# Cross-attention and mixture-of-experts kernel: the stretch before the steady loop is rebuilt, with group 0 in two half-width pipelines

## The chip, the core and the metric

The kernel runs on one core of a Trainium2 chip. The metric is the device time of one execution in microseconds, 160.6 us before the change (median of three runs). The engines are named as in the profile: PE (TensorE, matrix products), DVE (VectorE), ACT (ScalarE), POOL (GpSimd) and SP (which here only issues transfers). All eight PSUM banks (GU0 to GU2, Y, BQ, BK, BT, BV) are in use.

## What is computed

Sixteen sequences of 128 tokens with 128 features pass through a gated two-way cross-attention with a context of 120 tokens, and then through a top-2 mixture of 16 experts plus a shared expert.

```python
x = x + xattn(layernorm(x), ctx)
#   scores  = softmax(Qc Ks^T) ; char2sub = scores Vs ; scores2 = softmax(Qs Kc^T) ; sub2char = interp(scores2 Vc)
#   gate = sigmoid([char2sub, sub2char] Wg + bg) ; gate * char2sub + (1 - gate) * sub2char
x = x + ffn(layernorm(x))
#   router = sigmoid(x gate_w + gate_b) ; top 2 experts, their values normalised to sum 1
#   mlp(x) = (silu(x wg) * (x wu)) wd ; x + shared_mlp(x) + sum_k value_k * expert_k(x)
```

## The kernel before, in words

The 16 sequences are worked in eight groups of two (GB = 2, NG = 8, N = 256 columns). Each group goes through the same steps, each of them a function on every engine that takes part:

- The **front**: `transpose_ctx`, `char_keys`, `ctx_queries`, `transpose_x` and `scores` on PE, with `ctx_split`, `xt_apply`, `xT_copy`, `keys` on ACT and `ctx_rest`, `keys`, `row_max` on DVE. ACT takes the exponentials (`exps`), DVE divides by their sums (`normalise`).
- The **mixing**: `probs_t` and `mix_tokens` on PE (copied out by `pt_copy`, `z_split` on ACT and `z_rest` on DVE), then `mix(g, b)`, six matmuls for each half b of a group; ACT takes a tanh of it (`gate`), DVE multiplies (`mix`, `mix_base`), POOL sums (`mix_sum`).
- The **second layernorm**: `ln2_stats` on DVE, `ln2` on POOL, `h_apply` on ACT; `transpose_h` on PE; `ht_rest` on DVE makes the low part of the transposed tokens.
- The **experts**: `gate_up(f, c)` for c = 0 (shared) to 8 on PE, six matmuls each, three for c = 0, into the three GU banks in turn; ACT applies `silu`, DVE `up_mul`. Before chunk c + 3 can be written, `up_mul` of chunk c must have read its bank. The router (`logits`, `router_top`, `router_index`, `one_hot`, `sigmoids`, `weights`) makes a row of expert weights that PE transposes (`weights_t`), ACT copies (`weights_copy`) and SP sends through HBM (`weight_rows`: wT to w_rows, then w_rows to wbs on 64 partitions, twice). POOL multiplies it in (`weigh`), and PE takes `down(f, c)`.

Matmuls are split into a high and a low part, so three matmuls make one product (`split3`). The low parts of the expert weights are made in the kernel, by `ffn_hi` on ACT and `ffn_lo` on DVE.

What follows what is written out by hand: one list of calls per engine, and each engine runs its list strictly in order, with semaphores between the lists. There is a prologue, then a loop over t in which `gate_up(t)` is the backbone and the front of group t + 3, the mixing of t + 2, the second layernorm of t + 1 and `down(t - 2)` are set into it at fixed places. Before the loop the prologue runs the fronts of groups 0 to 2 and the mixing of 0 and 1. The front, mixing and router steps of every group share fixed banks (BK, BV, BT, BQ), and GU0 to GU2 and Y stand nearly empty until `gate_up(0, 0)`. Here and there PE runs products of a zero tile, `keep_warm(n, bank)`: 11 calls' worth at the start (WARM_UP) and 25 in eight places of the prologue.

The lines that the profile names most: L782 `keep_warm`, L776 to L778 `split3`, L838 `probs_t`, L877 `transpose_h`, L931 `down`, L630 `up_mul`, L416 `silu`, L374 `exps`, L563 `mix_base`, L650 `ffn_lo`, L209 and L214 `weight_rows`, L313 `weigh`.

## Time and profile before

| | |
|---|---|
| time, median of three runs (lowest, highest) | 160.6 us (160.28, 160.78) |
| time of the profiled execution | 160.83 us |
| its span, first to last instruction | 159.0 us |
| PE busy | 147.9 us, 93% |
| DVE, ACT, POOL busy | 112.5, 101.6, 79.7 us |

The span is 1.83 us shorter than the execution's own time, and the execution is 0.23 us above the median. Times in the trace count from the span's start. A matmul with plain f32 operands leaves two records, one with the split parts leaves one. A PE that is busy is not at its peak, since matmuls overlap, so the distance from start to start is the better price of one.

### The profile page before, as it was taken

What the parts mean: (1) busy time and instruction counts of PE and PEld (TensorE: products, weight loads), DVE (VectorE), ACT (ScalarE), POOL (GpSimd) and SP (SyncE); (2) the same over time, 40 slices, a digit from 0 to 9 for tenths busy, and PEclk for the clock granted to TensorE, in tenths of its full rate; (3) what the DMA queues carried; (4) which work ended last, traced back from release to release, by engine and by line L of the source; (5) the groups of instructions that cost most, each with busy time, mean ns of one, the idle gap of its engine ahead of it and who ended that gap; (6) DMA issues with size and microseconds to landing.
All of it is one profiled execution on the core that took longest, in us unless ns stands there. A gap on an engine that the chain in (4) does not pass through costs nothing.

```text
span 159.0 us, 3663 instructions
## 1 busy us (share of the span) xinstructions
PE 147.9 (93%) x1210; PEld 143.4 (90%) x1210; DVE 112.5 (71%) x410; ACT 101.6 (64%) x281; POOL 79.7 (50%) x141
## 2 busy tenths in 40 slices
PE   7998979569799899999999999999999999999993
PEld 7988979458699899999999989999999999999992
DVE  6358779796886888758775788568857676855381
ACT  3178677637789889648863895478739547925200
POOL 3340534218600399149513970399039717988080
PEclk9999999999999999999999999999999999999999
DMA  5799900000290074007500570039005802914802
GB/s 155 218 344 237 217 20 0 2 4 0 70 198 4 6 165 101 4 4 169 128 4 2 138 165 4 0 87 207 12 0 130 177 0 68 213 26 113 188 4 66
DMA packets 10413, 14.51 MB, mean 91 GB/s; under 512 B 1243, under 2 KB 8859, under 8 KB 9371
## 3 DMA queue, kind: packets, MB, share of 16 engines
q1 hardware_dynamic: 10107, 13.89, 37.2%
q10 hardware_dynamic: 288, 0.39, 0.9%
q8 instruction: 10, 0.16, 0.4%
q14 instruction: 8, 0.07, 0.1%
HBM read 13.10 MB, written 1.18 MB: 90 GB/s over the span
## 4 chain that ended last, share of the span: by engine, by line
PE 76%; ACT 9%; DVE 7%; POOL 3%; issue 3%; POOLq 0%; DVEq 0%; ACTq 0%
PE Y L931 18%; PE GU L776 9%; PE GU L778 9%; PE GU L777 9%; PE GU L782 3%; PE BQ L887 3%; PE BQ L931 3%; PE BT L827 2%; PE BK L776 2%; PE BT L828 2%; PE BQ L839 2%; PE BQ L846 2%; PE BQ L848 1%; PE BK L778 1%; PE BK L777 1%
## 5 line engine op out<-in xcount | busy, mean ns | idle before, releaser
L313 POOL TENSOR_TENSOR hid<-wbs,mul 128x256 f32<-128x256 f32 x60 | 42.7, 749 | 5.3 <-PE Y L931 4.9
L630 DVE TENSOR_TENSOR mul<-GU,sil 128x256 f32<-128x256 f32 x64 | 26.7, 421 | 16.6 <-ACT sil L416 16.1
L416 ACT ACTIVATE sil<-GU 128x256 f32<-128x256 f32 (+1 forms) x72 | 26.4, 381 | 6.2 <-PE GU L778 6.0
L931 PE MATMUL Y<-wd,hid 128*128 128x128 f32 x252 | 29.9, 275 | 0.0
L931 PEld LDWEIGHTS Y<-wd,hid 128*128 128x128 f32 x252 | 29.0, 192 | 0.0
L301 POOL TENSOR_TENSOR x<-s2c,xc 128x256 f32<-128x256 f32 x8 | 5.9, 732 | 32.3 <-DVE xc L563 32.3
L776 PE MATMUL GU<-hT_hi,wg_hi 128*128 128x256 f32 x64 | 19.6, 306 | 1.0 <-DVE mul L630 1.0
L778 PE MATMUL GU<-hT_hi,wu_lo 128*128 128x256 f32 x64 | 18.1, 283 | 0.0
L776 PE MATMUL GU<-hT_hi,wu_hi 128*128 128x256 f32 x64 | 18.1, 282 | 0.0
L778 PE MATMUL GU<-hT_hi,wg_lo 128*128 128x256 f32 x64 | 18.0, 281 | 0.0
L777 PE MATMUL GU<-hT_lo,wg_hi 128*128 128x256 f32 x64 | 18.0, 281 | 0.0
L777 PE MATMUL GU<-hT_lo,wu_hi 128*128 128x256 f32 x64 | 18.0, 281 | 0.0
L776 PEld LDWEIGHTS GU<-hT_hi,wg_hi 128*128 128x128 f32 x64 | 12.1, 189 | 1.3 <-DVE mul L630 1.2
L282 POOL TENSOR_TENSOR rs<-ve,halfc 128x2 f32<-128x2 f32 x8 | 5.7, 707 | 14.5 <-DVE ve L575 14.5
L777 PEld LDWEIGHTS GU<-hT_lo,wg_hi 128*128 128x128 f32 x64 | 12.2, 190 | 0.0
L777 PEld LDWEIGHTS GU<-hT_lo,wu_hi 128*128 128x128 f32 x64 | 12.1, 189 | 0.0
L776 PEld LDWEIGHTS GU<-hT_hi,wu_hi 128*128 128x128 f32 x64 | 12.0, 188 | 0.0
L778 PEld LDWEIGHTS GU<-hT_hi,wg_lo 128*128 128x128 f32 x64 | 12.0, 188 | 0.0
L778 PEld LDWEIGHTS GU<-hT_hi,wu_lo 128*128 128x128 f32 x64 | 12.0, 187 | 0.0
L270 POOL TENSOR_TENSOR ve<-mv,epsc 128x2 f32<-128x2 f32 (+1 forms) x5 | 1.5, 298 | 20.1 <-DVE mv L518 20.1
L374 ACT ACTIVATE prob<-BT,nmx 128x120 f32<-128x120 f32 (+1 forms) x32 | 11.2, 367 | 0.2
L380 ACT ACTIVATE pT<-BQ 128x512 f32<-128x512 f32 x8 | 4.8, 596 | 9.2 <-PE BQ L839 9.2
(180 smaller groups left out, 407.4 us busy)
## 6 DMA issues: line engine op xcount, KB each, us to landing
wbs<-w_rows SPq DMA_DIRECT2D x16, 512.0 KB, 5.6
out<-yout SPq DMA_DIRECT2D x8, 128.0 KB, 6.0
x_all<-x SPq DMA_DIRECT2D x4, 128.0 KB, 5.7
wg<-wg_in SPq DMA_DIRECT2D x1, 512.0 KB, 7.4
wu<-wu_in SPq DMA_DIRECT2D x1, 512.0 KB, 8.4
x_all<-x SPq DMA_DIRECT2D x1, 512.0 KB, 8.8
wd<-wd_in SPq DMA_DIRECT2D x1, 512.0 KB, 6.6
c_all<-ctx_in SPq DMA_DIRECT2D x4, 120.0 KB, 5.7
```

What stands on the lines that cost most here:

```text
L282: tt(rs2[:], ve2[:], halfc[:, 0:GB], ALU.pow).then_inc(s_rs2, 1)
L301: tt(x2[:, g % 2, :, :], s2c[:], xc[:], ALU.add).then_inc(s_x2, 1)
L313: tt(hid[:, f % 2, c - 1, :], wbs[:, f % 2, c - 1, :], mul[:, f % 2, c - 1, :], ALU.mult)\
L374: fn(prob[:, b, side, 0:k], BT[:, (2 * b + side) * 128:(2 * b + side) * 128 + k], ACT.Exp, bias=nmx[:, b, side:side + 1], scale=SCALE, acc ...
L380: fn(pT[:].rearrange("p b s n -> p (b s n)"), BQ[:], ACT.Copy).then_inc(s_pte, 1)
L416: fn(sil[0:p, c % GR, :], GU[c % GR][0:p, 0:N], ACT.Silu).then_inc(s_sil, 1)
L630: tt(mul[:, f % 2, c - 1, :], GU[c % GR][:, N:2 * N], sil[:, c % GR, :], ALU.mult).then_inc(s_mul, 1)
L776: mm(dst, w_hi, r_hi, start=first, stop=False, skip_group_check=True)
L777: mm(dst, w_hi, r_lo, start=False, stop=False, skip_group_check=True)
L778: return mm(dst, w_lo, r_hi, start=False, stop=True, skip_group_check=True)
L782: mm(bank[:, 0:128], warm_up[:], warm_up[:], start=True, stop=True)
L931: last = mm(out_bank(f)[:, b * 128:(b + 1) * 128], src[:, b * 128:(b + 1) * 128], wd[:, c, :], start=(c == 0 and b == 0), stop=(c == NF - ...
```

## The change

The same products are computed. What is changed is the order of the calls up to t = 3, the banks, and the width of some steps of group 0:

- Banks become tables by group (`TC`, `TX`, `G1`, ...): the first groups use GU0 to GU2 and Y, which the experts don't need yet.
- Group 0 goes from scores to second layernorm in two halves, one sequence each: `row_max_half`, `exps_half`, `normalise_half`, `probs_t_half`, `mix_tokens_half`, `z_split_half`, `mix_base_half`, `ln2_stats_half`. Its sum x2 (`mix_sum_half`) moves from POOL to DVE, and its normalised tokens (`h_half`) from ACT to DVE.
- The loop is unrolled for t = 0 to 2 and written in another order. Before `gate_up(0, 0)` stand the fronts of groups 0 to 3 and part of that of 4, and the mixing of 0 and 1 with the first half of that of 2. `down(0, ...)` is taken among `gate_up(1, ...)` and `gate_up(2, ...)`, one step of t earlier than before. From t = 3 the loop stands as it was, `down` included.
- WARM_UP is 9 instead of 11, and 11 `keep_warm` matmuls remain in the prologue instead of 25.
- `cst` is loaded by SP, and x of group 0 by ACT behind the first weights; x of group 2 comes ahead of the bias rows, the last x and ctx ahead of `wu`.

The core of the diff:

```diff
-    WARM_UP = 11
+    WARM_UP = 9
...
+        def banks(first, then):
+            return list(first) + [then] * (NG - len(first))
+
+        TC = banks([Y, GU[1], GU[1]], BK)
+        TX = banks([Y, BT, GU[1]], BV)
+        G1 = banks([BT, BQ, BV], BT)
+        G2 = banks([GU[2], GU[2], GU[2]], BK)
+        S_HALF, PT_HALF, Z_HALF = [GU[0], Y], [GU[2], BQ], [GU[0], Y]
+        SC = banks([None, BT, GU[2]], BT)
+        PT = banks([None, GU[1]], BQ)
+        ZB = banks([None, Y, BV], BQ)
+        MX = [banks([BQ, Y, BQ], BV), banks([GU[0], GU[2], Y], BK)]
+        TH = banks([GU[1], BK], BV)
+        LG = banks([Y, BV], BQ)
+        TW = banks([BK, BQ], BT)
...
-            load_x(0, 0, GB)
+            sp.dma_start(cst[:], const_in[:, 0:256]).then_inc(s_cst, 16)
...
+            load_x(2, 2 * GB, 3 * GB)
             sp.dma_start(brow[:], bias_row.partition_broadcast(128)).then_inc(s_brow, 16)
-            load_x(2, 2 * GB, 3 * GB)
             load_ctx(2, 2 * GB, 3 * GB)
...
+            sp.dma_start(wsh[:], wsh_in[:, 0:128]).then_inc(s_ffn[2], 16)
+            sp.dma_start(wg[:], wg_in).then_inc(s_ffn[0], 16)
+            load_x(4, 4 * GB, B)
+            load_ctx(4, 4 * GB, B)
+            sp.dma_start(wu[:], wu_in).then_inc(s_ffn[1], 16)
...
+            def rstd_half(b):
+                pool.wait_ge(s_ve2, b + 1)
+                tt(rs2[:, b:b + 1], ve2[:, b:b + 1], halfc[:, b:b + 1], ALU.pow).then_inc(s_rs2, 1)
...
+            def normalise_half(b):
+                dve.wait_ge(s_e, 2 * (b + 1))
+                nc.vector.reciprocal(rinv[:, b, :], rsum[:, b, :]).then_inc(s_ri, 1)
+                dve.wait_ge(s_ri, b + 1)
+                tt(probn[:, b, :, :], prob[:, b, :, :], rinv[:, b, :].unsqueeze(2).broadcast_to([128, 2, 128]),
+                   ALU.mult).then_inc(s_pn, 1)
 
...
+            def mix_base_half(b):
+                dve.wait_ge(s_mixed[b], 1)
+                dve.wait_ge(s_xb, 1)
+                tt(xc[:, b, :], c2s[:, b, :], xb[:, b, :], ALU.add).then_inc(s_xc, 1)
+
+            def mix_sum_half(b):
+                dve.wait_ge(s_xc, b + 1)
+                dve.wait_ge(s_mixed[b], 2)
+                tt(x2[:, 0, b, :], s2c[:, b, :], xc[:, b, :], ALU.add).then_inc(s_x20, 1)
 
...
+            def h_half(b):
+                dve.wait_ge(s_rs2, b + 1)
+                nc.vector.tensor_scalar(h[:, 0, b, :], x2[:, 0, b, :], mv2[:, b, 0:1], rs2[:, b:b + 1],
+                                        ALU.subtract, ALU.mult).then_inc(s_h0, 1)
+
...
+            z_rest_half(1)
+            ctx_rest(3)
+            row_max(2)
+            normalise(1)
+            mix(0, 0)
+            ffn_lo(0, 1)
+            mix_base_half(0)
+            keys(3)
+            mix_sum_half(0)
+            mix(0, 1)
+            ln2_stats_half(0)
+            mix_base_half(1)
+            normalise(2)
+            z_rest(1)
+            dve.wait_ge(s_hi[2], 1)
+            tt(wsh_lo[:], wsh[:], wsh_hi[:].bitcast(fp32), ALU.subtract).then_inc(s_wshl, 1)
+            mix_sum_half(1)
+            h_half(0)
+            ln2_stats_half(1)
+            ctx_rest(4)
+            mix(1, 0)
+            h_half(1)
+            ffn_lo(1, 0)
             ffn_lo(0, 0)
-            z_rest(0)
-            ctx_rest(2)
-            ln1_stats(3, 4)
-            normalise(1)
-            ffn_lo(1, 0)
-            mix(0, 1)
-            mix(0, 0)
-            mix_base(0)
...
+            xT_copy(3)
+            gate(1, 0)
+            pt_copy(2)
+            gate(1, 1)
+            xt_apply(4)
+            ht_hi(0)
+            ht_copy(0)
+            z_split(2)
+            silus(0, 0, 3)
+            router_exp(0)
+            exps(3)
+            silu(0, 3)
+            gate(2, 0)
+            gate(2, 1)
+            silu(0, 4)
+            weights_copy(0)
+            keys(4)
+            silu(0, 5)
+            xT_copy(4)
+            h_apply(1)
+            silu(0, 6)
+            ht_hi(1)
+            ht_copy(1)
+            silu(0, 7)
...
-            transpose_ctx(2)
-            keep_warm(2, Y)
-            mix_tokens(0)
-            keep_warm(6, Y)
+            transpose_ctx(3)
+            pe.wait_ge(s_wvr, 4)
+            char_keys(2)
+            pe.wait_ge(s_e, 4)
+            mix_tokens_half(1)
+            pe.wait_ge(s_clo, 3)
+            transpose_x(2)
+            pe.wait_ge(s_gd, 3)
+            keep_warm(2, GU[2])
+            scores(2)
             pe.wait_ge(s_wvs, 2)
+            pe.wait_ge(s_pte, 2)
+            mix(0, 0)
+            pe.wait_ge(s_zlo, 1)
             mix(0, 1)
-            mix(0, 0)
-            char_keys(2)
+            pe.wait_ge(s_clo, 4)
+            ctx_queries(3)
+            pe.wait_ge(s_e, 8)
+            char_keys(3)
+            pe.wait_ge(s_xT, 3)
             probs_t(1)
-            keep_warm(2, Y)
-            ctx_queries(2)
-            transpose_x(2)
+            pe.wait_ge(s_zlo, 2)
+            keep_warm(5, Y)
             mix_tokens(1)
-            transpose_ctx(3)
-            keep_warm(3, Y)
-            scores(2)
-            keep_warm(2, Y)
+            pe.wait_ge(s_ga, 3)
+            transpose_x(3)
+            pe.wait_ge(s_gd, 4)
+            transpose_ctx(4)
+            pe.wait_ge(s_mixed[0], 2)
+            probs_t(2)
+            pe.wait_ge(s_zlo, 3)
+            mix(1, 0)
+            pe.wait_ge(s_e, 12)
+            mix(1, 1)
+            pe.wait_ge(s_ga, 4)
+            scores(3)
+            pe.wait_ge(s_pte, 3)
             transpose_h(0)
-            keep_warm(2, Y)
+            pe.wait_ge(s_xT, 4)
+            mix_tokens(2)
+            pe.wait_ge(s_clo, 5)
+            ctx_queries(4)
+            pe.wait_ge(s_mixed[1], 2)
+            gate_up(0, 0)
+            pe.wait_ge(s_mixed[0], 4)
             pe.wait_ge(s_ffn[3], 16)
             logits(0)
-            mix(1, 1)
-            mix(1, 0)
-
-            for t in range(NG):
+            pe.wait_ge(s_htlo, 1)
+            gate_up(0, 1)
+            pe.wait_ge(s_mixed[1], 4)
+            gate_up(0, 2)
+            gate_up(0, 3)
+            gate_up(0, 4)
+            pe.wait_ge(s_zlo, 4)
+            transpose_x(4)
+            gate_up(0, 5)
+            pe.wait_ge(s_pte, 4)
+            mix(2, 0)
+            pe.wait_ge(s_lg, 1)
+            mix(2, 1)
+            pe.wait_ge(s_gd, 5)
+            weights_t(0)
+            pe.wait_ge(s_e, 16)
+            char_keys(4)
+            gate_up(0, 6)
+            gate_up(0, 7)
+            gate_up(0, 8)
+            pe.wait_ge(s_wT, 1)
+            transpose_h(1)
+            pe.wait_ge(s_mixed[0], 6)
+            probs_t(3)
+            pe.wait_ge(s_ga, 5)
+            scores(4)
+            pe.wait_ge(s_xT, 5)
+            logits(1)
```

Two places show how instructions move. The first is PE's list around the first expert chunk. Before the change it reads (wsh marks `gate_up(0, 0)`, L782 the zero tile, probn `probs_t(2)`, hT with gate_w `logits(0)`):

```order
L782 MATMUL Y<-warm_up 128x128 x2
L877 MATMUL BV<-cst,h 128x128 x2
L782 MATMUL Y<-warm_up 128x128 x2
L887 MATMUL BQ<-gate_w,hT 128x16 x2
...
L776 MATMUL GU<-hT_hi,wsh_hi 128x256
L777 MATMUL GU<-hT_lo,wsh_hi 128x256
L778 MATMUL GU<-hT_hi,wsh_lo 128x256
L776 MATMUL BT<-c_hi,at_hi 128x256
L777 MATMUL BT<-c_lo,at_hi 128x256
L778 MATMUL BT<-c_hi,at_lo 128x256
L838 MATMUL BQ<-cst,probn 128x128
```

In the change the same place of PE's list, from the scores of group 3 on:

```order
L1079 MATMUL BT<-gk,xT 128x120
L1080 MATMUL BT<-xT,gk 128x128
L1139 MATMUL GU<-cst,h 128x128 x2
L1118 MATMUL BV<-pT,c_all 128x128 x2
L1120 MATMUL BV<-pT,xt 128x128 x2
...
L1047 MATMUL GU<-hT_hi,wsh_hi 128x256
L1048 MATMUL GU<-hT_lo,wsh_hi 128x256
L1049 MATMUL GU<-hT_hi,wsh_lo 128x256
L1145 MATMUL Y<-gate_w,hT 128x16 x2
L1047 MATMUL GU<-hT_hi,wg_hi 128x256
L1048 MATMUL GU<-hT_lo,wg_hi 128x256
```

The zero products around `transpose_h(0)` are gone, real work of groups 2 to 4 stands there, and the expert chunks follow the first one with only the router's product between them, where before the change `probs_t(2)` and the rest of two groups' work came first.

The second place is ACT's list through the first expert group, in the change (ez is `router_exp(0)`, prob `exps(3)`, gt `gate(2, 0)` and `gate(2, 1)`):

```order
L490 ACT_TABLE_LOAD
L490 ACTIVATE sil<-GU 64x256
L490 ACTIVATE sil<-GU 128x256 x2
L479 ACT_TABLE_LOAD
L479 ACTIVATE ez<-top 128x4
...
L490 ACT_TABLE_LOAD
L490 ACTIVATE sil<-GU 128x256
L457 ACTIVATE gt<-BQ 128x128
L457 ACTIVATE gt<-Y 128x128
L490 ACTIVATE sil<-GU 128x256
```

Before the change it reads, from the first load on:

```order
L416 ACT_TABLE_LOAD
L416 ACTIVATE sil<-GU 64x256
L364 ACTIVATE xT<-BV 128x256
L411 ACTIVATE wT<-BT 16x256
L416 ACTIVATE sil<-GU 128x256
...
L416 ACTIVATE sil<-GU 128x256
L374 ACT_TABLE_LOAD
L374 ACTIVATE prob,rsum<-BT,nmx 128x120
```

The number of table loads is 16 in both lists, but a pair of them now lies between the third and the fourth `silu` of group 0, where before the change the first pair lay behind the seventh.

## Rows read from the trace of the kernel before

**Rows 1.** The page, parts 1 and 2: PE's busy time; PE busy and granted clock by slice.

```profile
PE 147.9 (93%) x1210; PEld 143.4 (90%) x1210; DVE 112.5 (71%) x410; ACT 101.6 (64%) x281; POOL 79.7 (50%) x141
...
PE   7998979569799899999999999999999999999993
...
PEclk9999999999999999999999999999999999999999
```

**Rows 2.** Busy time by stage: stage, its us, then PE, PEld, DVE, ACT, POOL.

```profile
0.00:7.85 7.85, 6.82 (x37) 6.81 (x37) 3.70 (x12) 1.96 (x4) 2.89 (x16) 1.00 0.65 187
7.85:21.85 14.00, 12.28 (x98) 11.34 (x97) 9.99 (x34) 11.21 (x36) 4.05 (x10) 1.00 0.93 233
21.85:33.59 11.74, 9.90 (x81) 9.37 (x81) 10.38 (x43) 7.33 (x28) 4.36 (x9) 1.00 0.00 1
33.59:38.70 5.11, 3.48 (x30) 3.01 (x28) 4.51 (x26) 2.19 (x5) 2.98 (x5) 1.00 0.01 3
38.70:49.42 10.72, 9.62 (x79) 9.19 (x77) 7.16 (x29) 9.19 (x29) 3.79 (x7) 1.00 0.43 99
49.42:62.68 13.26, 12.63 (x105) 12.12 (x104) 11.53 (x44) 11.80 (x34) 8.32 (x14) 1.00 0.38 83
62.68:79.26 16.58, 16.45 (x141) 16.15 (x140) 12.28 (x45) 12.04 (x34) 9.41 (x15) 1.00 0.32 73
```

**Rows 3.** Waits of PE, 0 to 62 us: who waited for whom, us, times, longest.

```profile
PE BQ L838 <- DVE probn L544: 1.5, 1, 1.5
PE BV L877 <- ACT h L395: 1.3, 1, 1.3
PE GU L782 <- DVE warm_up L652: 1.0, 1, 1.0
PE GU L776 <- DVE mul L630: 1.0, 1, 1.0
PE BK L776 <- DVE c_lo L524: 0.8, 1, 0.8
```

**Rows 4.** Timeline of PE: start, us, line, op, records; the stages' first instructions among them.

```profile
1.03 5.06 PE L782 MATMUL GU<-warm_up 128*128 128x128 f32 x22 [1.03 <-DVE warm_up L652]
5.89 0.85 PE L941 MATMUL GU<-meanm,aw 128*128 128x1 f32 x4
...
13.94 1.50 PE L782 MATMUL Y<-warm_up 128*128 128x128 f32 x12
...
33.59 0.28 PE L776 MATMUL GU<-hT_hi,wsh_hi 128*128 128x256 f32 x1
...
38.70 0.36 PE L776 MATMUL GU<-hT_hi,wg_hi 128*128 128x256 f32 x1
...
79.26 0.28 PE L776 MATMUL GU<-hT_hi,wsh_hi 128*128 128x256 f32 x1
```

**Rows 5.** Timeline of DVE: the same step, `mix_base`, twice.

```profile
24.56 0.77 DVE L563 TENSOR_TENSOR xc<-c2s,xb 128x256 f32<-128x256 f32 x1
...
38.01 0.43 DVE L563 TENSOR_TENSOR xc<-c2s,xb 128x256 f32<-128x256 f32 x1
```

**Rows 6.** Timeline of ACT at the first silu.

```profile
37.89 1.28 ACT L416 ACT_TABLE_LOAD   x1
39.19 0.38 ACT L416 ACTIVATE sil<-GU 64x256 f32<-64x256 f32 x1
```

**Rows 7.** Timeline of SP's queue: group 0's expert weights sent to HBM and back.

```profile
40.12 0.34 SPq L209 DMA_DIRECT2D w_rows<-wT  x1
41.56 1.10 SPq L214 DMA_DIRECT2D wbs<-w_rows  x2
```

**Rows 8.** Landing of the wbs transfers, 0 to 62 us, from issue.

```profile
DMA to landing us min/median/max: 4.6/5.6/6.7
```

**Rows 9.** Timeline of POOL: `weigh(0, 1)` to `weigh(0, 8)`.

```profile
56.96 5.58 POOL L313 TENSOR_TENSOR hid<-wbs,mul 128x256 f32<-128x256 f32 x8
```

More of the change, by code:

```diff
@@ new lines, in _ @@
+            silu(1, 0)
+            z_split(3)
+            h_apply(2)
+            silus(1, 1, 3)
+            ctx_split(5)
+            ht_copy(2)
+            silu(1, 3)
+            ht_hi(2)
+            silu(1, 4)
+            router_exp(1)
+            gate(3, 1)
+            exps(4)
+            gate(3, 0)
+            router_exp(2)
+            silu(1, 5)
+            xt_apply(5)
+            weights_copy(1)
+            silu(1, 6)
+            pt_copy(4)
+            silu(1, 7)
+            keys(5)
@@ L468, in _ @@
+            silu(1, 8)
+            silus(2, 0, 2)
+            h_apply(3)
+            silus(2, 2, 4)
+            z_split(4)
+            xT_copy(5)
+            weights_copy(2)
+            silus(2, 4, 6)
+            xt_apply(6)
+            ctx_split(6)
+            ht_copy(3)
+            ht_hi(3)
+            silu(2, 6)
+            exps(5)
+            for t in range(3, NG):
                 n = t + 3
@@ L715, in _ @@
                                   iota[:].rearrange("p (c h) -> p h c", h=2)).then_inc(s_order, 1)
-            router_top(0)
             router_index(0)
             one_hot(0)
-            ln1_stats(6, NG)
-            normalise(2)
-            mix(1, 1)
-            for t in range(NG):
+            sigmoids(0)
+            keys(4)
+            weights(0)
+            ln2_stats(1)
+            up_muls(0, 3, 5)
+            mix(2, 0)
+            mix(2, 1)
+            up_mul(0, 5)
+            normalise(3)
+            mix_base(2)
+            ln1_stats(5, 6)
+            ht_rest(1)
+            up_muls(0, 6, 8)
+            ln2_stats(2)
+            up_mul(0, 8)
+            up_mul(1, 0)
+            router_top(1)
+            row_max(4)
+            z_rest(3)
+            up_muls(1, 1, 3)
+            ctx_rest(5)
+            up_mul(1, 3)
+            ln1_stats(6, 7)
+            ht_rest(2)
+            up_mul(1, 4)
+            router_index(1)
+            one_hot(1)
+            sigmoids(1)
+            router_top(2)
+            weights(1)
+            normalise(4)
+            mix(3, 1)
+            mix(3, 0)
+            up_mul(1, 5)
+            mix_base(3)
+            sigmoids(2)
+            up_muls(1, 6, 8)
+            router_index(2)
+            one_hot(2)
+            ln2_stats(3)
+            up_mul(1, 8)
+            up_mul(2, 0)
+            weights(2)
+            up_mul(2, 1)
+            ln1_stats(7, NG)
+            up_mul(2, 2)
+            z_rest(4)
+            keys(5)
+            up_mul(2, 3)
+            finish(0)
+            up_mul(2, 4)
+            row_max(5)
+            ctx_rest(6)
+            up_mul(2, 5)
+            ht_rest(3)
+            router_top(3)
+            up_mul(2, 6)
+            router_index(3)
+            one_hot(3)
+            normalise(5)
+            mix(4, 1)
+            for t in range(3, NG):
                 n = t + 3
@@ new lines, in _ @@
+            transpose_h(2)
+            gate_up(1, 3)
+            gate_up(1, 4)
+            pe.wait_ge(s_zlo, 5)
+            logits(2)
+            pe.wait_ge(s_mixed[1], 6)
+            pe.wait_ge(s_ffn[4], 32)
+            down(0, 0)
+            down(0, 1)
+            pe.wait_ge(s_clo, 6)
+            mix(3, 1)
+            pe.wait_ge(s_htlo, 3)
+            mix(3, 0)
+            gate_up(1, 5)
+            gate_up(1, 6)
+            down(0, 2)
+            down(0, 3)
+            gate_up(1, 7)
@@ new lines, in _ @@
+            pe.wait_ge(s_e, 20)
+            char_keys(5)
+            pe.wait_ge(s_lg, 3)
+            weights_t(1)
+            down(0, 4)
+            down(0, 5)
+            pe.wait_ge(s_wT, 2)
+            probs_t(4)
+            gate_up(1, 8)
+            down(0, 6)
+            pe.wait_ge(s_pte, 6)
+            mix_tokens(4)
+            down(0, 7)
+            gate_up(2, 0)
+            gate_up(2, 1)
+            gate_up(2, 2)
+            gate_up(2, 3)
+            pe.wait_ge(s_ga, 6)
@@ new lines, in _ @@
+            weights_t(2)
+            pe.wait_ge(s_mixed[0], 8)
+            transpose_x(5)
+            gate_up(2, 4)
+            pe.wait_ge(s_mixed[1], 8)
+            ctx_queries(5)
+            gate_up(2, 5)
+            down(0, 8)
+            pe.wait_ge(s_wT, 3)
+            scores(5)
+            pe.wait_ge(s_gd, 6)
+            transpose_ctx(6)
+            pe.wait_ge(s_xT, 6)
+            transpose_h(3)
+            gate_up(2, 6)
+            pe.wait_ge(s_zlo, 6)
+            logits(3)
@@ L1006, in _ @@
+            pe.wait_ge(s_clo, 7)
+            mix(4, 1)
+            gate_up(2, 7)
+            gate_up(2, 8)
+            pe.wait_ge(s_htlo, 4)
+            mix(4, 0)
+            for t in range(3, NG):
                 n = t + 3
```

580 lines of the change are left out of this document (342 added, 238 removed).

## The prediction

> **What bounds the kernel now.** I read the page first, then busy time by stage, PE's waits, and last the timelines around them. The page says that PE is busy for 147.9 us of 159.0, with the granted clock at full in all slices, so a gain can only come from the 11 us in which PE is idle or from work on PE that is of no use [rows 1]. The stages say where: PE's idle time (stage less its busy time) is 1.03, 1.72, 1.84, 1.63, 1.10 and 0.63 us in the six stages up to 62.68, and 0.13 in the seventh, a whole turn of the loop [rows 2]. From there PE sets the pace, until the end. So everything is decided before 62.68, and there 7.95 us are idle.
>
> The waits name the rest: 1.5 us for `probs_t(2)`, 1.3 for `transpose_h(0)`, 1.0 at the start, 1.0 for an `up_mul`, 0.8 for a `c_lo` [rows 3]. No engine is full there all the time: in the third stage DVE is busy for 10.38 of 11.74 us, in the second for 9.99 of 14.00 [rows 2]. These are waits of a dependence chain in strictly ordered lists. PE's list also holds zero products: 22 records from 1.03 to 5.89 (11 calls), and in the prologue 25 more calls, of which six take 1.50 us [rows 4].
>
> **A balance up to one point.** From `gate_up(3, 0)` on both programs are the same, and up to it both do the same real products. Before, it starts at 79.26 [rows 4]. This time is made of
>
> - start to the first matmul: 1.03 [rows 4];
> - 11 opening zero products: 5.89 - 1.03 = 4.86, 0.44 each [rows 4];
> - 25 inner ones at 1.50 / 6 = 0.25: 6.25 [rows 4];
> - idle time behind the start: 8.08 - 1.03 = 7.05 [rows 2];
> - the rest, real work: 79.26 - 1.03 - 4.86 - 6.25 - 7.05 = 60.07.
>
> After the change: 1.03, nine opening products 3.98, eleven inner ones 2.75, real work 60.07, sum 67.83, and the new waits W. If W is 0, the point lies at 67.8, 11.4 earlier; if the waits stay as they are, at 74.9, 4.4 earlier. The whole question is W.
>
> **The parts and their waits.**
>
> *Start.* Two zero products less: 0.88 us earlier, if `aw` has landed by 5.0. It is now the first transfer of its queue, ahead of the one that was issued before it. I take it as there; if not, the 0.88 goes. The x of group 0 is issued later and feeds a layernorm chain with slack. x of group 2 is now wanted by DVE ahead of `keys(0)`; it is issued one place earlier than before. I give 0.2 to this.
>
> *Group 0 in halves.* The exponentials of the first sequence no longer wait for the maxima of the second, so ACT and DVE overlap; the same data pass. Adding the durations in the new order by hand, each start where its releaser and its engine's own previous step end, the first `probs_t` comes some 2.5 us earlier, and little waits remain on PE: about 0.5 in all. Price on DVE: 12 more instructions, of which the sum x2 and h are new data. By the 0.43 of a 256-column step [rows 5] these two cost 0.86; the other ten cost only what an instruction costs besides its data, between 0 and 0.43; I take a third, 0.15, so 2.3 us in all. DVE has 4.0 us free in the second stage [rows 2], and that hides it; without that cover the 2.3 would be on the path.
>
> *Fronts of 3 and 4, and mixing of 2, ahead of `gate_up(0, 0)`.* The waits of 1.3 and 1.5 us are where PE had nothing else in its list. Now it has `scores(3)` ahead of `transpose_h(0)`, and `probs_t(2)` stands ahead of the first mix of group 1. But DVE is then the engine with the longest list: from `row_max(2)` to `ht_rest(0)` I find it without a pause, since four `ffn_lo`, three `normalise` and two rests share it with the second layernorm. By my addition `transpose_h(0)` comes near 29 and `gate_up(0, 0)` near 31, only 2 to 3 us earlier than 33.59 [rows 4]; what is won is that PE has done more by then. Waits on PE left there: 0.4 for `keys(2)`, 0.6 for `normalise(2)`.
>
> *The first expert group.* Before, 5.11 us lie between `gate_up(0, 0)` and `gate_up(0, 1)` [rows 4]; now the chunks follow at once, until `gate_up(0, 3)` needs the first `up_mul`. That one waits for a `silu`, which waits for the table load, 1.30 us from load to first silu [rows 6], behind `z_split(2)`. I find 0.8 us of waiting at chunks 3 and 4, and 0.5 at chunks 6 and 8, where ACT first does two loads and `exps(3)`. Only 0.3 of this is new against the wait of 1.0 that stood there [rows 3].
>
> The Trainium skill, "ScalarE: Activation LUTs", sections "What ACT_TABLE_LOAD costs" and "Table sets: the hidden batching unit", speaks against this place: it puts a switch of sets at about 2.66 us, load and drain together, and says to batch calls by set. The trace has 1.30 in front of the next activation [rows 6], and no drain shows. By the page the two switches would cost 2.7 us more there; as a case of its own it stands below.
>
> *t = 1 and 2.* `down(0, 1)` now stands ahead of `mix(3, 1)` in PE's list, a turn earlier. It needs the first `weigh`. Before, the row leaves at 40.12, the broadcasts are issued from 41.56 to 42.66 and land 4.6 to 6.7 us after their issue [rows 7, 8], so near 48, but POOL starts at 56.96, behind other work [rows 9]. The round trip is thus 8 to 9 us and was hidden for 8 more. Between `weights_t(0)` and `down(0, 1)` PE now has some 10.7 us of work. I take no wait, with 0 to 2 as bounds.
>
> *Handing over.* My additions sum to W = 2.5. They leave out contention. `mix_base` took 0.77 us once and 0.43 another time [rows 5], and some dozen such steps lie on DVE between 20 and 35 us, with POOL at work in a third to half of this time [rows 2]; five or six at 0.34 make 1.9. W = 4.4.
>
> **Sum.** 67.83 + 4.4 = 72.2, 7.0 us earlier than 79.26. Behind that PE is full as before, so the end moves as much: 160.83 - 7.0 = 153.8 for the profiled execution, and 153.6 for a median that is 0.23 lower. For bounds, W of 1.5 gives 150.7, and W unchanged 156.2.
>
> **The rivals.**
>
> *DVE's list is late all through.* All twelve contended steps at 0.77 cost 4.1 instead of 1.9, and with the 1 us that ACT's loads may add, W is 7.6 and the time 156.8. For it speaks DVE's 88% in the third stage, against it the free 4.0 us of the second [rows 2].
>
> *`down(0, 1)` waits for the broadcast.* If the row is copied 1 us later than I think and lands in 6.7, PE stands for 2 us with everything behind it: 155.6.
>
> *The table switch costs what a load and a drain of equal length would.* Two more loads of 1.28 on ACT behind chunk 2, of which 0.3 are covered: 2.3 us, 155.9. The rows show no gap behind a load [rows 6].
>
> *The change does nothing.* The zero products filled idle time; without them PE waits just as long for the chain (W = 7.05 + 3.5). Then only the earlier start is left, and if `aw` decides that too, 160.6. Against it: the chain itself is cut by the halves.
>
> *Slower: PE falls to its lower clock.* The opening products lie 0.22 us apart per record (4.86 / 22), later ones 0.125 (1.50 / 12) [rows 4]: half the pace, the lower of the two levels, though the column of the granted clock shows full speed there [rows 1]. Fourteen inner zero products go. If PE fell to that pace in the prologue, where some 25 us of its work lie between 8 and 35 us, each us at the lower level would cost one more; from 7 us of such work on, the change loses, and with 12 it ends near 165.6. Against it: a gap of 1.5 us [rows 3] left no slow stretch behind it. The Trainium skill, "TensorE: Matmul & The Clock Gate", Part 1, has the array throttled by default and released by activity, which is what this rival needs.
>
> **How the numbers follow.** Forecast (150.7 to 155.3): 0.60. DVE late (155.3 to 158.5): 0.22. Broadcast: 0.06. Table switch: 0.02. Nothing: 0.05, half of it within 0.3%, the bound below which this measurement can't tell a change. Lower clock: 0.05. The range 150.7 to 157.6 leaves out nothing, the lower clock and a fifth of the second case, and a few hundredths below. Faster: 0.60 + 0.22 + 0.06 + 0.02 + 0.025 = 0.92; same 0.03; slower 0.05.
>
> **What would show it.** Right: `gate_up(3, 0)` near 72, PE's idle time before it near 5.4, `gate_up(0, 1)` within 1.5 us of `gate_up(0, 0)`, DVE without a pause from 20 to 31. The steps fail if the first `weigh` is named as a releaser of PE, if PE's records in the prologue lie 0.22 apart, or if ACT is idle behind a table load. It would be wrong if a turn of the loop behind t = 3 took longer than the 16.58 us of the seventh stage [rows 2], for then POOL or DVE carries a debt past the point at which I stop counting.

## The result, and the profile after

The changed kernel takes 151.4 us (median of four runs, 151.19 to 151.8), against 160.44 for the kernel before in the runs beside it: a ratio of 0.944, interval 0.941 to 0.947. The forecast was 153.6, so the step was taken as 7.0 us and is 9.0. The profiled execution took 151.8, its span is 150.0. Of the runs below, four executions that took over 1.5% longer than the fastest of their kernel are left out of medians and ratios.

Its page, parts 1 and 2 (busy time; PE busy and granted clock by slice), to be held against [rows 1]:

```profile
PE 143.2 (95%) x1178; PEld 139.0 (93%) x1178; DVE 114.3 (76%) x422; ACT 101.1 (67%) x281; POOL 80.1 (53%) x143
...
PE   7989999987999999999999999999999999999992
...
PEclk9999999999999999999999999999999999999999
```

Of the holes of before (7, 5, 6 and 7 in the sixth, eighth, ninth and eleventh slice) 8 and 7 are left in the ninth and tenth, and the column shows the clock granted in full throughout. PE's busy time fell by only 4.7 us, while the span fell by 9.0: the other 4.3 are idle time. Busy time by stage (columns as in [rows 2]; the first five stages end at the first real `wo` product, `mix(0, 0)`, `gate_up(0, 0)`, the end of `gate_up(0, 8)` and `gate_up(3, 0)`, the sixth at about `gate_up(4, 0)`):

```profile
0.00:6.57 6.57, 5.27 (x29) 5.03 (x29) 3.62 (x11) 1.94 (x4) 2.42 (x14) 1.00 0.71 188
6.57:19.88 13.31, 12.60 (x98) 11.65 (x99) 11.38 (x47) 10.69 (x40) 4.76 (x15) 1.00 1.07 256
19.88:31.39 11.51, 10.96 (x89) 9.95 (x87) 10.64 (x36) 10.27 (x31) 4.29 (x8) 1.00 0.04 11
31.39:42.06 10.67, 9.83 (x74) 9.03 (x75) 10.00 (x42) 9.69 (x26) 3.61 (x6) 1.00 0.01 2
42.06:70.74 28.68, 28.27 (x243) 27.86 (x241) 25.68 (x104) 22.64 (x67) 18.50 (x33) 1.00 0.49 108
70.74:87.30 16.56, 16.39 (x142) 16.18 (x141) 12.25 (x45) 12.03 (x34) 11.46 (x18) 1.00 0.41 90
```

Up to `gate_up(3, 0)`, now at 70.74 instead of 79.26, PE is idle for 1.30 + 0.71 + 0.55 + 0.84 + 0.41 = 3.81 us, 1.03 of them ahead of the first matmul. The balance of the prediction, filled with what was measured: 1.03 start, 4.01 opening zero products, 3.21 inner ones (busy time; 2.94 from start to start), 2.78 waits, and 59.71 left for real work, 70.74 in all. The turn behind it, from `gate_up(3, 0)` to `gate_up(4, 0)` at 87.27, takes 16.53, against 16.58 before [rows 2].

PE's waits in this kernel, the whole span (us, times, longest), for [rows 3]:

```profile
PE GU L1053 <- DVE warm_up L850: 1.0, 1, 1.0
PE GU L1047 <- issue: 0.5, 1, 0.5
PE GU L1047 <- DVE c2s L718: 0.4, 1, 0.4
PE GU L1047 <- DVE hid L820: 0.4, 1, 0.4
PE GU L1047 <- DVE mul L824: 0.4, 1, 0.4
PE BK L1047 <- DVE c_lo L663: 0.4, 2, 0.2
```

The waits of 1.5 for `probs_t(2)` and 1.3 for `transpose_h(0)` are gone, and none above 0.5 has come in their place. The 0.4 ahead of `gate_up(0, 0)` is put down to a `c2s` that this step doesn't wait for; of what it does wait for, `ht_rest(0)` ends last, at 31.13. PE's timeline in the same kernel shows the stages' first instructions (start, us; in brackets the idle time before and its releaser), for [rows 4]:

```profile
5.04 0.55 PE L1201 MATMUL BK<-meanm,aw 128*128 128x1 f32 x4
...
14.21 0.33 PE L1097 MATMUL GU<-cst,probn 128*128 128x128 f32 x1
...
29.32 0.38 PE L1139 MATMUL GU<-cst,h 128*128 128x128 f32 x2
...
31.39 0.36 PE L1047 MATMUL GU<-hT_hi,wsh_hi 128*128 128x256 f32 x1 [0.44 <-DVE c2s L718]
...
32.17 0.36 PE L1047 MATMUL GU<-hT_hi,wg_hi 128*128 128x256 f32 x1
...
34.28 0.38 PE L1047 MATMUL GU<-hT_hi,wg_hi 128*128 128x256 f32 x1 [0.42 <-DVE hid L820]
...
49.62 1.14 PE L1183 MATMUL Y<-wd,hid 128*128 128x128 f32 x8
```

`gate_up(0, 0)` comes only 2.20 us earlier than before, `gate_up(0, 1)` 6.53: the long hole between the two is closed. The chunk that waits for `up_mul` is now `gate_up(0, 3)`, and `down(0, 0)` and `down(0, 1)`, the eight records at 49.62, start without a wait.

### The profile page after: what moved, and what is told of

The parts are those of the page before. It is cut to its first block, busy times and chain, and to the rows that moved or that the text cites. A ratio compares the mean times of both kernels' runs of the same rounds, so it can differ in the third digit from the quotient of the medians.

```text
span 150.0 us, 3695 instructions
## 1 busy us (share of the span) xinstructions
PE 143.2 (95%) x1178; PEld 139.0 (93%) x1178; DVE 114.3 (76%) x422; ACT 101.1 (67%) x281; POOL 80.1 (53%) x143
## 4 chain that ended last, share of the span: by engine, by line
PE 80%; DVE 8%; DMA 4%; ACT 3%; issue 2%; POOL 1%; SPq 1%; DVEq 0%
PE Y L1183 19%; PE GU L1047 11%; PE GU L1049 10%; PE GU L1048 10%; DMA aw<-attn_w 4%; PE BQ L1183 3%; PE BK L1047 2%; PE BQ L1098 1%; PE BT L1080 1%; PE BQ L1120 1%; PE BQ L1118 1%; PE BT L1079 1%; PE BQ L1145 1%; PE BK L1048 1%; PE BK L1049 1%
## 5 line engine op out<-in xcount | busy, mean ns | idle before, releaser
L1183 PE MATMUL Y<-wd,hid 128*128 128x128 f32 x252 | 30.6, 275 | 0.0
L1047 PE MATMUL GU<-hT_hi,wg_hi 128*128 128x256 f32 x64 | 20.1, 314 | 0.8 <-DVE hid L820 0.4
L324 POOL TENSOR_TENSOR x<-s2c,xc 128x256 f32<-128x256 f32 x7 | 5.4, 768 | 22.8 <-DVE xc L735 22.8
L305 POOL TENSOR_TENSOR rs<-ve,halfc 128x2 f32<-128x2 f32 x7 | 5.0, 709 | 15.0 <-DVE ve L762 15.0
L422 ACT ACTIVATE prob<-BT,nmx 128x120 f32<-128x120 f32 (+1 forms) x24 | 8.4, 365 | 0.0
L485 ACT ACTIVATE wT<-BT 16x256 f32<-16x256 f32 x6 | 2.2, 371 | 8.2 <-PE BT L1151 8.2
```

The lines of the kernel that those rows point to most:

```text
L305: tt(rs2[:], ve2[:], halfc[:, 0:GB], ALU.pow).then_inc(s_rs2, 1)
L324: tt(x2[:, g % 2, :, :], s2c[:], xc[:], ALU.add).then_inc(s_x2, 1)
L422: fn(prob[:, b, side, 0:k], bank[:, at + side * 128:at + side * 128 + k], ACT.Exp, bias=nmx[:, b, side:side + 1], scale=SCALE, accum_out=r ...
L485: fn(wT[:, g % 2, :], TW[g][0:E, 0:N], ACT.Copy).then_inc(s_wT, 1)
L1047: mm(dst, w_hi, r_hi, start=first, stop=False, skip_group_check=True)
L1183: last = mm(out_bank(f)[:, b * 128:(b + 1) * 128], src[:, b * 128:(b + 1) * 128], wd[:, c, :], start=(c == 0 and b == 0), stop=(c == NF - ...
```

## The experiments

**The theory.** Up to 43 us the dependence chain, mostly through DVE, sets the places of `mix(0, 0)` and `gate_up(0, 0)`. The gain is idle time of PE that now holds work of groups 2 to 4, and a shorter chain for group 0; the zero products taken out were cover and not work in the way (this last part did not hold, see below). **The rivals:** that removing the zero products is itself the gain; that DVE's list sets the time whatever the halves do; that PE's clock has a part in it.

In the table, ratios are to the kernel before on the same chip, with their intervals; then the starts of `gate_up(0, 0)`, `gate_up(3, 0)` and `gate_up(7, 0)` in the profile, in us. In the kernel before these are 33.59, 79.26 and 137.74.

| kernel | ratio | (0, 0) | (3, 0) | (7, 0) |
|---|---|---|---|---|
| changed kernel | 0.944 (0.941 to 0.947) | 31.39 | 70.74 | 128.59 |
| changed kernel again | 0.946 (0.943 to 0.949) | 31.61 | 71.30 | 129.15 |
| no inner zero products | 0.951 (0.948 to 0.954) | 31.52 | 70.75 | 128.61 |
| the same again | 0.950 (0.947 to 0.953) | 31.41 | 70.37 | 128.22 |
| 25 inner zero products | 0.957 (0.954 to 0.960) | 33.26 | 72.68 | 130.57 |
| kernel before without zero products | 1.010 (1.008 to 1.013) | 35.08 | 79.86 | 138.32 |
| start as before | 0.945 (0.942 to 0.948) | 31.82 | 71.29 | 129.15 |
| halves in step | 0.960 (0.956 to 0.964) | 33.23 | 72.63 | 130.51 |
| fill moved back | 0.965 (0.963 to 0.968) | 30.94 | 73.88 | 131.78 |
| lists reordered | 0.949 (0.946 to 0.952) | 30.97 | 70.83 | 128.69 |
| POOL early | 0.947 (0.944 to 0.951) | 31.93 | 71.22 | 129.09 |
| no zero products, early row | 0.951 (0.948 to 0.954) | 31.62 | 70.80 | 128.66 |
| no zero products, row placed | 0.952 (0.949 to 0.955) | 31.27 | 70.62 | 128.48 |

**The zero products of the kernel before.** All 25 inner ones are taken out:

```diff
-            keep_warm(6, Y)
             scores(1)
             probs_t(0)
             transpose_ctx(2)
-            keep_warm(2, Y)
             mix_tokens(0)
-            keep_warm(6, Y)
...
```

> The kernel before without its 25 inner zero products (6.25 us of PE by the balance); all else as before. Theory A (before, they only filled time in which PE waits for the chain, so that the gain of the change comes from the work put into these places): 0 to -1 us against the kernel before, and idle time on PE ahead of gate_up(3, 0) grows from 8.1 to 13 us or more. Rival B (their removal is itself a good part of the gain): -3 us or more. Rival C (the clock): slower by 1 us or more.

Slower, by 1.0% (1.7 us). PE's busy time, granted clock, DMA share and GB/s by stretch in this run:

```profile
18.00:22.00 4.00, 1.47 (x11) 1.00 0.54 113
22.00:24.00 2.00, 2.00 (x12) 0.50 0.05 12
24.00:26.00 2.00, 2.00 (x14) 0.65 0.00 0
26.00:28.00 2.00, 1.89 (x17) 1.00 0.00 0
28.00:32.00 4.00, 1.44 (x12) 1.00 0.01 2
32.00:34.00 2.00, 2.00 (x11) 0.56 0.00 0
34.00:36.00 2.00, 2.00 (x13) 0.59 0.00 0
```

And the same stretches of the kernel before:

```profile
18.00:22.00 4.00, 3.14 (x26) 1.00 0.55 126
22.00:24.00 2.00, 2.00 (x18) 1.00 0.01 4
...
28.00:32.00 4.00, 2.32 (x19) 1.00 0.01 2
32.00:34.00 2.00, 1.84 (x16) 1.00 0.00 0
```

Behind each thin stretch the granted clock falls to about half, the lower of its two levels, and what PE loses so is, as an estimate, (0.50 + 0.35 + 0.44 + 0.41) x 2 = 3.4 us. `gate_up(3, 0)` is late by only 0.60, for PE is rid of the products. So rival B falls, rival C is right on the clock, and theory A held only by half: the products are cover for waits, and they also keep the clock. PE's idle time ahead of `gate_up(3, 0)` grew to 12.0 us and not to 13, since the slow stretches count as busy. The Trainium skill, "TensorE: Matmul & The Clock Gate", Part 1, calls the throttled clock the default and the fast one what activity releases; the trace agrees: the level fell behind the stretches from which the zero products had been taken, and stayed at 1.00 in the same places with them. The rest of the 1.9 by which the span is longer lies at the end, with the last row of weights (below).

**The work moved ahead of `gate_up(0, 0)`.** On PE:

```diff
-            pe.wait_ge(s_ga, 4)
-            scores(3)
             pe.wait_ge(s_pte, 3)
             transpose_h(0)
-            pe.wait_ge(s_xT, 4)
-            mix_tokens(2)
-            pe.wait_ge(s_clo, 5)
-            ctx_queries(4)
...
             gate_up(0, 2)
+            pe.wait_ge(s_ga, 4)
+            scores(3)
+            pe.wait_ge(s_xT, 4)
+            mix_tokens(2)
+            pe.wait_ge(s_clo, 5)
+            ctx_queries(4)
             gate_up(0, 3)
```

> The changed kernel with scores(3), mix_tokens(2) and ctx_queries(4), some 2.1 us of PE, moved from ahead of gate_up(0, 0) to behind gate_up(0, 2); on ACT z_split(2) and on DVE row_max(3) and z_rest(2) move behind the first silus and products with them. Theory A (this work fills a wait for the second layernorm, whose chain comes no earlier without it): gate_up(0, 0) within 0.4 us of 31.39 with about 2 us of new idle time ahead of it; of this 0.8 us come back at chunks 3 and 4, and the next bound, ACT's two table loads and exps(3), takes some more, so +0.4 to +1.7 us. Rival B (the wait was not there, and gate_up(0, 0) comes 1.5 us or more earlier): within 0.3 us, or faster.

`gate_up(0, 0)` came at 30.94, 0.45 earlier, but so did `mix(0, 0)` (19.42 against 19.88): from the one to the other 11.52 us pass, 11.51 in the changed kernel, as theory A has it. The run lost 2.6 to 3.1 us at `gate_up(3, 0)` against the two profiles of the changed kernel, and as much in all (155.18 against a median of 152.1 on the same chip), more than expected. Its PE timeline, and its stretches (columns as above):

```profile
28.77 0.41 PE L1139 MATMUL GU<-cst,h 128*128 128x128 f32 x2 [0.62 <-DVE h L747]
30.94 0.36 PE L1047 MATMUL GU<-hT_hi,wsh_hi 128*128 128x256 f32 x1 [1.76 <-DVE c2s L718]
```

```profile
28.00:32.00 4.00, 1.62 (x13) 0.98 0.00 0
32.00:34.00 2.00, 2.00 (x11) 0.50 0.04 8
34.00:36.00 2.00, 2.00 (x14) 0.68 0.00 0
36.00:40.00 4.00, 3.99 (x34) 1.00 0.00 0
```

The hole that the fill had closed is back (0.62 + 1.76), and behind it PE runs at the lower level: 0.08 + 1.0 + 0.64 = 1.7 us, as an estimate. Without these the loss is 0.9 to 1.4, within theory A, which had left out the clock. So this work gains twice: it fills a wait, and it is the activity that the zero products were there for.

**The halves.** Same instructions, the first half waiting for the second:

```diff
+            dve.wait_ge(s_e, 4)
+            normalise_half(0)
             normalise_half(1)
...
+            pe.wait_ge(s_pn, 2)
+            probs_t_half(0)
             probs_t_half(1)
...
+            pe.wait_ge(s_pte, 2)
+            mix_tokens_half(0)
             mix_tokens_half(1)
```

> The changed kernel with the two halves of group 0 no longer in two pipelines: same instructions, but both halves' exponentials behind each other on ACT (behind keys(1) and xT_copy(1)), both normalised only when all four exponentials are done, both transposed and mixed together. Theory A (the chain of group 0 sets the place of mix(0, 0) and through it that of gate_up(0, 0)): the first probs_t 1.2 to 1.8 us later than 14.21, mix(0, 0) 0.5 to 1.5 us later than 19.88, and +0.5 to +1.5 us in all. Rival B (DVE's list from 20 to 31 us sets the time and has no gap that the halves fill): within 0.3 us of the changed kernel.

In its PE timeline the first transposed probabilities come 2.73 us later, behind a new wait:

```profile
16.94 0.30 PE L1098 MATMUL GU<-cst,probn 128*128 128x128 f32 x1 [1.60 <-DVE probn L690]
```

Against the first profile of the changed kernel `mix(0, 0)` is 1.83 later, `gate_up(0, 0)` 1.84, `gate_up(3, 0)` 1.89 (1.33 against its second): the delay passes through. Theory A, with a larger price than expected at all three places, and in all 153.91 against 152.1 on the same chip; two of the five executions counted had a granted clock of 0.989, the profiled one had 1.00.

**The zero products of the changed kernel.** Put back, at its four places:

```diff
-            keep_warm(2, GU[0])
+            keep_warm(5, GU[0])
...
-            keep_warm(5, Y)
+            keep_warm(10, Y)
```

> The changed kernel with 25 inner zero products, as many as before, at its four places (5, 5, 5 and 10): 14 more, about 0.26 to 0.3 us each, 3.6 to 4.2 us of PE. Theory A (the chain runs through PE, and its list up to 20 us has little idle time left to take them in): +2 to +3.5 us. Rival B (there is as much slack as before, so the products are mere cover): under +0.8 us, the idle times shrink by as much as the products grow.

1.4 to 1.9 us at `gate_up(3, 0)` against the two profiles, less than half to half of what the 14 products take: just below theory A's range and above rival B's. So in this kernel more zero products would be in the way by about a third to a half of their time, and they are not mere cover. Next, all eleven are taken out, in two runs, and the changed kernel ran beside the second:

```diff
-            keep_warm(2, GU[0])
             scores_half(0)
...
-            keep_warm(5, Y)
             mix_tokens(1)
```

> The changed kernel without its 11 inner zero products (two ahead of scores_half(0), two ahead of probs_t_half(0), two ahead of scores(2), five ahead of mix_tokens(1)); they take 0.61 + 0.61 + 0.71 + 1.28 = 3.21 us on PE. Theory A (DVE and the chain of group 0 set the pace up to gate_up(0, 0), the products stand where PE would wait): between 0 and -0.8 us against the changed kernel, gate_up(0, 0) within 0.8 us of 31.39, and idle time of 2.4 us or more in the places that they leave. Rival B (PE's list itself is the bound there): -2.5 us or more. Rival C (PE falls to its lower clock without them): more than 1 us slower, with matmuls of 128 columns 0.22 us apart behind the gaps.

> The changed kernel itself, as a base on the same chip for the runs beside it. The last row of weights goes to memory and back in 1.4 us in its first profile; in the run without inner zero products it took 2.3 us, and the end was late by just this. Expected: 151.2 to 152.0 us; where the last row takes longer, the span is longer by as much.

> Once more the changed kernel without its 11 inner zero products. In its first profile gate_up(3, 0) started at 70.75, against 70.74 with them, and gate_up(7, 0) at 128.61 against 128.59; only the end was 0.9 us later, where the last row came back late. Theory D (the loss of about 1 us against the changed kernel lies in the end and in the chip, not in the products): within 0.4 us of the changed kernel on the same chip. Rival C (the products are needed, through the clock or a wait that the one profile does not show): 0.8 us or more slower than it.

With them out, the chain is where it was: `gate_up(0, 0)` at 31.52 and 31.41, PE waits 1.2 us for `pT` where five of them stood and 2.6 in all four places, and the granted clock is 1.00. This is theory A's picture, but not its time: by 128 us the runs without them are level or 0.9 ahead, and yet the ratio is higher, 0.951 and 0.950 against 0.944 and 0.946. On the same chip the medians are 152.6 and 152.1, between theory D and rival C, and the intervals overlap; rival C's lower clock doesn't show. (The second run of the changed kernel came just above what was expected, with its last row at 1.53.) In the profiles the end has it: from `gate_up(7, 0)` to the end of the span 22.3 to 22.6 us pass in the five runs without zero products, 21.3 to 21.7 in the nine with them. SP's queue in the second run without them, and in the changed kernel (start, us; a row of weights is written by the first line, and SP issues the second when it has landed):

```profile
133.41 0.31 SPq L226 DMA_DIRECT2D w_rows<-wT  x1
135.88 1.09 SPq L231 DMA_DIRECT2D wbs<-w_rows  x2
```

```profile
133.78 0.31 SPq L226 DMA_DIRECT2D w_rows<-wT  x1
135.19 1.09 SPq L231 DMA_DIRECT2D wbs<-w_rows  x2
```

The last row takes 2.47 us instead of 1.41, and PE then waits 0.90 us for POOL's first product. Two runs tried to move this row forward, without the zero products:

```diff
-                downs(t - 2, 4, NF)
+                downs(t - 2, 4, 7)
+                if t == NG - 1:
+                    pe.wait_ge(s_wT, t)
+                    weights_t(t)
+                downs(t - 2, 7, NF)
```

(the first has it ahead of `downs(t - 2, 4, NF)`).

> The changed kernel without its 11 inner zero products, and with weights_t(7) ahead of down(5, 4) instead of behind down(5, 8), so that the last row of weights leaves some 2 us earlier. Theory D (without the products the work up to 128 us is not later, in one pair of profiles 0.9 us earlier, and what is lost is lost at the end, where the last row comes back late and PE waits 0.7 to 0.9 us for its first product): no wait of PE for POOL's products at the end, gate_up(7, 0) at 128.2 to 129.1, and 150.6 to 151.6 us, 0.8 us or more faster than without the products alone. Rival C (the loss has another place): within 0.4 us of the run without the products, 152.3 to 152.9 us.

> As the run before (no inner zero products, an earlier last row), but with weights_t(7) between down(5, 6) and down(5, 7): wst of the last group is ready 2.9 us behind the start of down(5, 0), so that no wait stands there, and the row still leaves 0.9 us earlier than with the products' removal alone. Theory D (the time that removing the products wins is lost again to the last row's way): no wait for wst, at most 0.3 us of waiting for POOL's products at the end, a tail of 21.3 to 21.7 us from gate_up(7, 0) to the end of the span instead of 22.3 to 22.5, and 151.4 to 152.0 us. Rival C (the tail is longer for another reason): a tail of 22.2 us or more, 152.3 to 152.9 us.

Neither was faster, and both times fell into rival C's range. In the first the row took 1.42, but PE waited 1.1 us for `wst`, which is made only then; in the second nothing waited for `wst`, but the row, issued at 132.83, took 3.31 us, and PE stood for 0.63. So most of the loss is placed, with the last row and the products behind it, and theory D's remedy failed. Nine profiles with zero products had this row under way for 1.41 to 1.68 us, five without them for 1.42, 2.34, 2.47, 2.54 and 3.31.

The transfers say why. By queue (packets, MB, share), while the last row is under way in the second run without zero products, and in the changed kernel:

```profile
q1 hardware_dynamic: 32, 0.02, 3.0%
q8 instruction: 1, 0.02, 2.4%
```

```profile
q1 hardware_dynamic: 32, 0.02, 4.9%
```

One transfer of 16 KB on the queue named "instruction" stands in the row's way. By the packets of all 14 traces, nine of the 112 rows took 1.9 us or more, and in just these nine such a transfer was still running 0.7 us or more behind the row's issue; the others took 1.75 at most. In the run with the row placed, 15 of the row's 16 data packets had started by 133.83, the last at 135.08, as the transfer (134.04 to 135.10) ended. Around the last row it starts 5.3 to 6.5 us behind `gate_up(7, 0)` in the five runs without inner zero products, 3.9 to 4.9 with eleven, 1.9 with 25, and the row leaves 4.2 to 5.2 behind it. So what ties the two together is where this load of instructions falls: it moves with the length of PE's list. That it is PE's own is argued from this, and no run moved it by itself.

**The start.** The loads and WARM_UP as before:

```diff
-    WARM_UP = 9
+    WARM_UP = 11
...
-            sp.dma_start(cst[:], const_in[:, 0:256]).then_inc(s_cst, 16)
+            load_x(0, 0, GB)
...
+            act.dma_start(cst[:], const_in[:, 0:256]).then_inc(s_cst, 16)
             act.dma_start(aw[:, 0:4, :], attn_w[:, 0:512].rearrange("p (n d) -> p n d", n=4)).then_inc(s_aw[0], 16)
-            act.dma_start(x_all[:, 0:GB, :], x[0:GB].rearrange("b p d -> p b d")).then_inc(s_xin[0], 16)
```

> The changed kernel with the starting loads in their order of before (cst on ACT's queue ahead of aw, x of group 0 first on SP's) and 11 opening zero products. Theory A (the start is on the path, and what is behind it has no slack): the first real product at 5.9 instead of 5.04, and +0.7 to +0.9 us. Rival B (the chain of layernorm and loads behind it has slack enough): under +0.3 us.

The first real product comes at 5.89, 0.85 later, `ctx_queries(0)` 0.42 later (9.83 against 9.41), `mix(0, 0)` and `gate_up(0, 0)` 0.43. The ratio doesn't differ from that of the changed kernel, which is rival B's time; at `gate_up(0, 0)` it is between the two theories: half of the earlier start ends in a wait ahead of `ctx_queries(0)`.

**Two tries to improve on it.** First, the steps that PE waits for at chunks 3 and 4 ahead of others on DVE (with the moves on ACT and PE that the expectation lists):

```diff
             router_top(0)
-            z_rest(2)
             up_mul(0, 0)
-            mix_base(1)
+            z_rest(2)
+            up_mul(0, 1)
             ffn_lo(1, 1)
-            up_muls(0, 1, 3)
+            up_mul(0, 2)
+            mix_base(1)
```

> The changed kernel with the lists behind gate_up(0, 0) reordered for PE's waits at chunks 3 and 4 (0.42 and 0.41 us): on DVE up_mul(0, 0) ahead of z_rest(2), up_mul(0, 1) ahead of mix_base(1), ln1_stats(5, 6) later; on ACT silu(0, 3) ahead of the first load and silu(0, 5) ahead of the gates of group 2; on PE gate_up(0, 6) ahead of weights_t(0). Theory A (each of these waits is one step of DVE late, but DVE's list is full from 20 to 43 us, so a good part of what is won moves to the next step): the two waits gone, gate_up(0, 5) 0.6 to 0.9 us earlier than 36.62, and -0.2 to -0.8 us in all. Rival B (DVE is so full that the next wait takes all of it): within 0.2 us of the changed kernel, a new wait behind 40 us as long as those removed.

Both waits went, and three others came. Its PE timeline, rows with a wait behind 32.5 us:

```profile
39.77 0.38 PE L1046 MATMUL GU<-hT_hi,wg_hi 128*128 128x256 f32 x1 [0.60 <-DVE mul L822]
41.80 0.41 PE L1138 MATMUL BK<-cst,h 128*128 128x128 f32 x2 [0.34 <-ACT h L464]
48.83 0.39 PE L1046 MATMUL GU<-hT_hi,wg_hi 128*128 128x256 f32 x1 [0.49 <-DVE mul L822]
```

Rival B: from `gate_up(0, 0)` to `gate_up(3, 0)` 39.86 us pass, 39.35 and 39.69 in the two profiles of the changed kernel, and the ratio is no lower than its own. Second, on POOL:

```diff
             ln1(3, 5)
-            rstd_half(0)
-            rstd_half(1)
-            residual(0)
             base(1)
             base(2)
             base(3)
+            rstd_half(0)
+            rstd_half(1)
             mix_sum(1)
+            residual(0)
             ln2(1)
```

> The changed kernel with base(1) to base(3) on POOL in its idle time at 21 to 24 us instead of 30.2 to 32.8, and residual(0) behind mix_sum(1). Theory A (DVE's late steps there, ffn_lo(0, 0) with 1.22 us against 0.69 of its like and nmx with 0.59 against 0.17, are due to POOL's work beside them): ffn_lo(0, 0) 0.7 to 0.9 us, ht_rest(0) 0.3 to 0.6 earlier than 30.72, some DVE steps between 21 and 24 longer by 0.2 to 0.5 each, and -0.5 to +0.3 us in all. Rival B (the length has another cause): ffn_lo(0, 0) stays above 1.1 us, and the time within 0.2 us.

DVE's timeline in the changed kernel, and in this run:

```profile
21.45 0.69 DVE L698 TENSOR_TENSOR probn<-prob,rinv 128x512 f32<-128x512 f32 x1
...
29.58 1.22 DVE L844 TENSOR_TENSOR wg_lo<-wg,wg_hi 128x512 fp32r<-128x512 f32 x1
...
32.20 0.59 DVE L684 TENSOR_SCALAR nmx<-mx 128x4 f32<-128x4 f32 x1
```

```profile
20.95 0.65 DVE L684 TENSOR_SCALAR nmx<-mx 128x4 f32<-128x4 f32 x1
...
21.71 1.10 DVE L698 TENSOR_TENSOR probn<-prob,rinv 128x512 f32<-128x512 f32 x1
...
30.25 0.68 DVE L844 TENSOR_TENSOR wg_lo<-wg,wg_hi 128x512 fp32r<-128x512 f32 x1
...
32.60 0.17 DVE L684 TENSOR_SCALAR nmx<-mx 128x4 f32<-128x4 f32 x1
```

The long steps became short where POOL had gone (1.22 to 0.68, 0.59 to 0.17), and others became long where it had come. Theory A on the cause, and no gain: the steps at 21 us lie on the path too, `probs_t(1)` now waits 0.9, and `ht_rest(0)` comes at 31.10, later than 30.72 and not earlier. The Trainium skill, "GPSIMD Engine Reference", section "Specifications", says that POOL's memory interfaces are shared with VectorE, and names contention with VectorE's instructions that have two SBUF inputs or run in a mode with two ports. The trace agrees for `ffn_lo` and `normalise`, which have two inputs in SBUF, and for `ht_rest(0)`, which has one of them in PSUM and took 0.41 beside POOL's `base`, 0.43 without it. `nmx` has one input; which mode it runs in no run shows.

## Why the prediction was right, and where it was off

*The balance and its chain held.* The first `probs_t` is 2.78 us earlier (2.5 said), `transpose_h(0)` at 29.32 ("near 29"), `gate_up(0, 0)` at 31.39 ("near 31"), chunks 3 and 4 wait 0.83 (0.8), `down(0, 1)` and the first `weigh` keep nobody waiting, the first turn behind `gate_up(3, 0)` takes 16.53 (16.58), DVE has no pause from 20.40 to 36.

*The term that was mis-sized is "Handing over".* It put 1.9 us of contention on top of W = 2.5, and W came out as 2.78. (The waits that it lists, 0.5, 0.4, 0.6, 0.8 and 0.5, add up to 2.8 and not to 2.5.) Contention is there, but in few steps: 0.53 for `ffn_lo(0, 0)` and 0.42 for `nmx`, and the run with POOL early shows that PE feels little of it. Two expected waits didn't come, 0.4 and 0.6 for `keys(2)` and `normalise(2)`, nor the 0.5 at chunks 6 and 8; 0.48 ahead of `ctx_queries(0)` and 0.44 ahead of `gate_up(0, 0)` stand there instead. Against this, the inner zero products took 3.21 of busy time and not 2.75; counted alike, the 25 of before took 6.88 and not 6.25, so the price of 0.25 each was low for both. In all 70.74 instead of 72.2.

*Another 0.5 us lies behind `gate_up(3, 0)`*, and here a premise fails: the loop from t = 3 on does not stand as it was, and the programs are not the same from there. In ACT's list `ht_copy(t + 1)`, which `logits(t + 1)` waits for, now stands ahead of `ht_hi(t + 1)` and not behind it. Waits of PE's weight loads (us, times, longest) from `gate_up(3, 0)` to `gate_up(7, 0)`, before and after:

```profile
PEld BQ L887 <- ACT hT L401: 1.1, 4, 0.3
```

```profile
PEld BK L1047 <- DVE c_lo L663: 0.3, 1, 0.3
PEld BV L1139 <- issue: 0.2, 1, 0.2
```

The wait for the second of ACT's two copies, once a turn, is gone. From `gate_up(3, 0)` to `gate_up(7, 0)` 58.48 us pass in the kernel before and 57.85 now; the run of the kernel before without zero products has 58.46, and all other runs have 57.85 to 57.90. Of these 0.63 us 0.15 are lost behind `gate_up(7, 0)` (21.26 before, 21.41 now). No run undoes the swap alone.

*The start was counted in full* (0.88), and the run with the old start gives it 0.2 to 0.4 at `gate_up(0, 0)`: the rest is now the wait of 0.48 ahead of `ctx_queries(0)`, part of W.

*Of the rivals*, the table switch cost what the rows said: the first `silu` begins 1.29 us behind the load's start, and there is no gap behind it. "DVE's list is late all through" did not happen. The lower clock did not come in the changed kernel, but the reason given against it was weak: the kernel before had no slow stretch behind its gap of 1.5 because zero products lay around it. The runs show that the mechanism is real and cost, by the estimates above, 1.7 to 3.4 us of PE where thin stretches stood. What keeps it away in the changed kernel is that real work took the products' place: with the work moved back the clock fell, and without the last eleven products it did not.

*What gave the 8.5 us at `gate_up(3, 0)`*: undone one at a time, and held against the two profiles of the changed kernel, the halves are worth 1.3 to 1.9 us there, the fill ahead of `gate_up(0, 0)` 2.6 to 3.1 with the clock, the 14 zero products 1.4 to 1.9, the start 0 to 0.55. That is 5.3 to 7.5, if they add up, which was not tried; so 1.0 to 3.2 us have no run of their own, and the unrolled order of t = 1 and 2 was not undone by itself.
